# Third layer's attention: one group of value products per quad, maxima ahead of the copy, and a 3 + 2 split of the turned chunks

## The edit

`SPLIT` goes from 2 to 3, so VectorE copies three turned chunks of 128 columns and ScalarE the other two in one instruction (all 128 rows of the last one, too). All 20 products of a quad are made in one go at every fourth unit. VectorE takes the maxima of unit u+2 before it copies the turned chunks of unit u. ScalarE copies a pair's sums two units earlier.

```diff
-    SPLIT = 2
+    SPLIT = 3
...
-                    def sums(turn, quad, chunks):
+                    def sums(turn, quad):
...
-                        for c in chunks:
+                        for c in range(CH):
...
-                    SUMMED = ((0, 1), (2,), (3,), (4,))
...
                         for u in range(U):
                             ahead(scores, turn, u + 2, last)
                             turn_probs(turn, u)
-                            if u >= 4:
-                                sums(turn, u // 4 - 1, SUMMED[u % 4])
-                            elif not first:
-                                sums(turn - 1, QUADS - 1, SUMMED[u % 4])
+                            if u >= 4 and u % 4 == 0:
+                                sums(turn, u // 4 - 1)
+                            elif u == 0 and not first:
+                                sums(turn - 1, QUADS - 1)
...
-                        nc.scalar.copy(out[:, SPLIT:NT, :], ps[:, 5, 0:(NT - SPLIT) * P].rearrange("p (c n) -> p c n", n=P))
-                        nc.scalar.copy(out[0:CTX, NT, :], ps[0:CTX, 5, (NT - SPLIT) * P:(CH - SPLIT) * P]).then_inc(act_took, 1)
+                        nc.scalar.copy(out[:, SPLIT:CH, :],
+                                       ps[:, 5, 0:(CH - SPLIT) * P].rearrange("p (c n) -> p c n", n=P)).then_inc(act_took, 1)
...
-                            if u == PU + 3:
+                            if u == PU + 1:
                                 take_sums(turn, 0)
-                            elif u == 3 and not first:
+                            elif u == 1 and not first:
                                 take_sums(turn - 1, 1)
...
                         for u in range(U):
+                            ahead(row_max, turn, u + 2, last)
                             copy_first(turn, u)
-                            ahead(row_max, turn, u + 2, last)
```

More of the change, by code:

```diff
@@ L1768, in turn_probs @@
                                 ins.then_inc(turned, 1)
-                    def sums(turn, quad, chunks):
+                    def sums(turn, quad):
                         pair, i = quad // PQ, quad % PQ
                         n = b * BU + turn * U + quad * 4 + 3
[L1773 to L1779, removed]
-                        for c in chunks:
+                        hold(pe, dve_took, 1 + n + 1)
+                        hold(pe, act_took, 1 + n + 1)
+                        if i == 0:
+                            hold(pe, v_placed, b * HP + turn * 2 + pair + 1)
+                            hold(pe, taken, b * HP + turn * 2 + pair + 1)
+                        for c in range(CH):
                             n = P if c < NT else CTX
@@ L1786, in sums @@
                                                        stop=(c == CH - 1), tile_position=(0, j * D))
-                        if CH - 1 in chunks:
-                            ins.then_inc(summed, 1)
+                        ins.then_inc(summed, 1)
                     def turn_inverse(turn, pair):
@@ L1820, in body @@
                         if last:
-                            sums(turn, QUADS - 1, range(CH))
+                            sums(turn, QUADS - 1)
                             turn_inverse(turn, 1)
```

## The computation

```python
def _L2_xattn_ref(image_embeds, latents, ...):   # (4, 77, 128), (4, 512, 128)
    x, l = layer_norm(image_embeds, ...), layer_norm(latents, ...)
    q = l @ Wq
    k, v = jnp.split(jnp.concatenate([x, l], axis=1) @ Wkv, 2, axis=-1)
    q, k, v = (to_heads(q), to_heads(k), to_heads(v))          # 16 heads of 64
    w = jnp.einsum('bhqd,bhkd->bhqk', q * scale, k * scale)    # 512 x 589 keys
    w = jax.nn.softmax(w, axis=-1)
    out = jnp.einsum('bhqk,bhkd->bhqd', w, v)
    return out.transpose(0, 2, 1, 3).reshape(B, S_lat, INNER) @ Wo
```

## The kernel as it stood

| what | value |
|---|---|
| device time, median of three | 2169.49 us |
| device time of the profiled execution | 2168.51 us |
| its span in the trace | 2166.6 us |
| stretch of this layer's attention | about 857 to 1517 us |
| TensorE busy, and granted clock, 1218.0 to 1302.9 us | 84.9 of 84.9 us, 1.00 |
| VectorE, ScalarE busy in the same 84.9 us | 47.1 us, 68.6 us |
| from one first-chunks copy to the one eight units later (1234.45, 1251.43, 1268.40, 1285.38, 1302.37) | 16.98 us |
| ScalarE copy of two turned chunks, and of the last one (77 rows) | 0.37 us, 0.26 us |
| ScalarE cast of queries, copy of a pair's sums | 0.62 us, 0.59 us |
| four turns of the widened inverses on TensorE, start to the next scores | 0.38 us |

### Its profile

The page is one execution under the profiler, slowest core; times in us unless marked ns, Lnnn a source line. Parts: engine busy times, 40 slices in busy tenths (PEclk is TensorE's granted clock), DMA queues, the critical chain, the costliest instruction groups (busy, mean ns, idle before and its releaser), DMA issues. The chain is left out here.

```text
span 2166.6 us, 43325 instructions
## 1 busy us (share of the span) xinstructions
PE 1844.3 (85%) x13052; PEld 1269.1 (59%) x13052; DVE 1263.8 (58%) x2891; ACT 1154.5 (53%) x2497; POOL 632.8 (29%) x552
## 2 busy tenths in 40 slices
PE   5689899789797887999999999999689699997452
PEld 4557556678787783665666566566455433334452
DVE  5633477348787856555554654655588677774221
ACT  4123355156554646785785785777257256664121
POOL 2000010147765743332232331332111311110333
PEclk9879899699999998999999999999799789999597
DMA  2200000000000000000000000000200000000101
GB/s 93 109 1 0 0 1 1 1 1 1 1 1 1 1 1 1 2 1 2 2 1 3 1 1 2 2 1 1 106 1 1 1 1 1 2 1 1 48 13 55
DMA packets 18757, 25.03 MB, mean 12 GB/s; under 512 B 1995, under 2 KB 15759, under 8 KB 17807
## 3 DMA queue, kind: packets, MB, share of 16 engines
q1 hardware_dynamic: 17551, 20.65, 2.8%
q0 software_dynamic: 1024, 2.10, 0.3%
HBM read 17.64 MB, written 5.11 MB: 10 GB/s over the span
## 5 line engine op out<-in xcount | busy, mean ns | idle before, releaser
L1350 POOL TENSOR_TENSOR l1f_sums<-l1f_sim 128x2048 f32<-128x2048 f32 x64 | 238.3, 3734 | 136.3 <-DVE l1f_chosen L1497 120.5
L1383 PE MATMUL ps<-l1f_diagonal,l1f_chosen 128*128 128x128 f32 x2048 | 239.9, 278 | 23.7 <-DVE l1f_chosen L1497 15.3
L1383 PEld LDWEIGHTS ps<-l1f_diagonal,l1f_chosen 128*128 128x128 f32 x2048 | 236.1, 194 | 33.1 <-DVE l1f_chosen L1497 17.5
L1940 DVE COPY l2x_probsT<-ps 128x256 f32<-128x256 f32 x256 | 108.7, 425 | 238.0 <-PE ps L1766 237.4
L1869 ACT ACTIVATE product_keys<-ps,l2x_neg_max 128x589 f32<-128x589 f32 x256 | 193.1, 754 | 64.0 <-DVE l2x_neg_max L1934 59.4
L1934 DVE TENSOR_REDUCE l2x_neg_max<-ps 128x1 f32<-128x589 f32 x256 | 194.6, 761 | 11.3 <-PE ps L1751 11.3
L2491 DVE TENSOR_REDUCE l3f_neg_max<-ps 128x2 f32<-128x1024 f32 x128 | 156.4, 1226 | 67.1 <-PE ps L2373 66.8
L1676 POOL TENSOR_TENSOR l2x_q_low<-early_experts,l2x_q_high 64x512 fp32r<-64x512 f32 x128 | 162.4, 1268 | 107.0 <-ACT l2x_q_high L1843 92.6
L1783 PE MATMUL ps<-l2x_probsT,product_keys 128*64 128x256 f32 (+1 forms) x1280 | 192.0, 398 | 1.0 <-ACT l2x_probsT L1878 1.0
L1766 PE MATMUL ps<-ident,product_keys 128*128 128x128 f32 (+1 forms) x1280 | 190.0, 278 | 1.3 <-ACT product_keys L1869 1.3
L1497 DVE SCALAR_TENSOR_TENSOR l1f_chosen<-l1f_sums,l1f_top,ps 128x1024 f32<-128x1024 f32 x128 | 157.6, 1273 | 34.8 <-ACT ps L1444 34.0
(11 more groups left out here) (432 smaller groups left out, 3481.8 us busy)
## 6 DMA issues: line engine op xcount, KB each, us to landing
early_experts<-in_l0f_w SPq DMA_DIRECT2D x2, 1024.0 KB
early_experts<-in_l3f_w SPq DMA_DIRECT2D x1, 2048.0 KB, 7.7
product_keys<-in_l3f_w SPq DMA_DIRECT2D x1, 2048.0 KB, 12.8
sorted_rows<-zeros SPq DMA_DIRECT2D x1, 1472.0 KB, 16.7
l3m_rows<-sorted_rows SPq DMA_DIRECT2D x4, 320.0 KB, 4.4
product_keys<-in_l1f_wq SPq DMA_DIRECT2D x1, 1024.0 KB, 7.1
product_keys<-in_l1f_wqT SPq DMA_DIRECT2D x1, 1024.0 KB, 9.1
sorted_y<-l3m_y SPq DMA_DIRECT2D x2, 512.0 KB, 3.2
```

The costliest lines, as they stand in the source:

```text
L1350: nc.gpsimd.tensor_tensor(sums[:, n % SUM_SLOTS].rearrange("p h (i j) -> p h i j", i=K), sim[:, t % 2, h:h + 2, :].unsqueeze(3).broadcast_ ...
L1383: ins = nc.tensor.matmul(TURNED[:, c * P:(c + 1) * P], chosen[:, n % CHOSEN_SLOTS, h % 2, c * P:(c + 1) * P], diagonal[:, t % 2, h, :], st ...
```

## Forecast, written ahead of the run

TensorE was taken to bound the stage. Grouping's 67 us was expected to be lost to waits: 40 us more over 32 periods, less some 1 us a batch, net about +33 us, so 2202 us (range 2160 to 2225).

## Measured

Change in run time: +1.6%.

The kernel after takes 2204.05 us (median of 4 runs, 2200.61 to 2205.65), 34 us more than before: the ratio is 1.0158, with a 95% interval of 1.0145 to 1.0171. Its profiled execution has a span of 2202.6 us, 36.0 us more than before. The last addition of a batch (VectorE, once in each of the four) stands at 1004.2 us for the first batch and at 1529.5 for the last in the trace before, and at 1013.2 and 1566.3 after: 175.1 us a batch against 184.4. The last of these additions stands 36.8 us later, of which 1.6 us were there when the stage began (first scores at 855.35 and 856.98 us), so 35 us of the loss arise in this stage.

What follows compares the result with a forecast made beforehand.

Steps and rivals of the forecast that it cites:

- TensorE gets back 1.05 us a quad, 67 us in all: One group of 20 products costs TensorE some 2.53 us in place of 3.57: 1.05 us a quad, 64 times, 67 us.
- The bare units fall back on the loops: A quad's other three units, without products: loop through maxima and exponentials takes 2.9 us for two, TensorE needs 2.36.
- VectorE's copy would grow from 0.42 to 0.56 us and delay the turns: Turned chunks, one buffer: VectorE's copy grows from 0.42 to about 0.56 us, behind the maxima; 1.5 us a unit.
- ScalarE's casts and its copy of the sums hold up the exponentials: ScalarE's four casts and copy of the sums (0.62 and 0.59 us each) fall into product-free units, delaying exponentials.
- The sum: Eight units 18.2 us against 16.98, times 32: 40 us more; first units 1 us a batch faster; net about +33.
- The way to the other side: Waits overlap with the 2.5 us product group, most of 67 us stays; with half, 2136 us; chance of faster 0.2.

## Looking back

### Why the prediction was right

The way was forecast rightly; that the time came within 2 us is in part luck, as the point on the sum shows. The main cause of the measured 34 us: with a quad's 20 value products in one go, TensorE's three other units of the quad come so close together that they run into the loops through VectorE and ScalarE, where TensorE was busy without a gap before, and ScalarE's small extra work stands in these loops. The regrouping alone, put into the kernel before, took 2206.3 us against 2169.1 (ratio 1.0168, 1.0151 to 1.0185), and eight units went from 16.98 to 18.16 us; the rest of the change without the regrouping took 2163.9 us.

- **TensorE gets back 1.05 us a quad, 67 us in all.** The 1.05 us holds, the 67 is a little high: the kernel before already makes the last quad of each batch in one go, so 60 quads are regrouped and not 64, which is 63 us. The forecast took 0.11 us a product and 0.35 us for each start of a group from units with eight, four and no products. In the trace after, a unit's turns begin at 1272.03 us and the next scores at 1275.05, 3.02 us with 0.50 us of turns: the group of 20 costs 2.52 us, where 2.53 were forecast. With ScalarE's extra work, the maxima, the exponentials and the copies all cut to 8 columns the kernel took 2113.0 us and eight units 15.43 us in place of 16.98, so three quarters of the 2.10 us of two quads show once hardly anything holds TensorE up. The price of a group lies where TensorE goes over from the 128-column turns to the 64-column products and back: in the trace before, the weight load stands idle for 0.16 us as products begin and for 0.39 us before the scores that follow. The Trainium skill, "TensorEngine Tiling (Array Packing)", section Key Properties, says that changing the tiling mode drains TensorE; these idle times agree with it.
- **The bare units fall back on the loops.** The forecast put the loop of scores, maxima and exponentials at 2.9 us for two units and the one through the turned chunks at 1.5 us a unit, where TensorE alone needs 1.18. After, a batch's first units, with no products between, follow each other in 1.57 us on average (scores at 1229.92, 1231.67, 1233.22 and 1234.62), against 1.79 before. With ScalarE's extra work cut to 8 columns the kernel took 2172.0 us and eight units 17.05: these loops alone eat the saving. With the maxima cut as well it took 2160.3 us, so the maxima alone don't do it; the exponentials and the copies were not cut one by one.
- **VectorE's copy would grow from 0.42 to 0.56 us and delay the turns.** It takes 0.55 us, and TensorE waits 24.4 us for it ahead of the turns. In itself it costs nothing: with the products spread over the units again, this copy and this order gave 2163.9 us, 5 us better than before.
- **ScalarE's casts and its copy of the sums hold up the exponentials.** They do, and they make nearly all of the loss: cut to 8 columns of 512 they bring the kernel from 2204.1 to 2172.0 us, level with the 2169.1 before. Putting the copy of the sums two units later, with nothing left out, brings it to 2189.7 us, since a copy of 0.59 us and a cast of 0.61 us then no longer stand together between the turned chunks' copy and the exponential that TensorE waits for.
- **The sum.** Eight units at 18.2 us were forecast; the trace has 18.23. The forecast then counted the difference, 1.25 us, 32 times, eight a batch, 40 us, took off 1 us a batch for the first units and came, with an allowance, to 33 us, 2202 us in all. The 1 us holds: with the products spread and all else as after, a batch's scores take 1.1 us less. The term that was too high is the 40 us: six such periods in the middle of a batch (its 13th to its 61st unit) take 6.9 us more (108.85 against 101.91), the rest of its units 0.6 us more, so that a batch's scores take 7.5 us more and not 9, and all four 30 us and not 36. The other 5 us are a term that the forecast didn't have: the three steps between batches took 44.7 to 45.3 us in place of 43.4, each with about 3.4 us at the lower clock level (1.2 GHz). The two nearly cancel, and that part of the agreement is luck. Before each of these falls TensorE had idle gaps all through the batch, busy for some 17 to 18 us in 20. The traces of this stage in which it was busy almost without a gap (the kernel before, the one with the products spread again, the one with all the other engines' work cut) have no such stretch, and the five others have two or three each. So the stretches seem to come with the gaps; no run varied that alone.
- **The way to the other side.** Waits that fall together with the product group were to save half of the 67 us. They fall together in part only: VectorE and ScalarE do stand idle for 1.7 to 2.6 us around each group. It is argued from the program, and no run tried it, that they have too little stored work to fill this time, as two units' scores are all that is ahead and the turned chunks have one buffer.

### What to carry to other kernels

A saving on the busiest engine is worth the distance to the next loop, not its own size: here TensorE's 63 us shrank to nothing, since the loops through the other engines needed about as long, and then turned into a loss where ScalarE's small extra work stood in them. Work in small parts between the units of a loop can hide the loop's latency even where each part has a price of its own (here 0.35 us); before gathering it, follow one period by start times, with every extra instruction of the half-idle engines at its place, and count how many such periods really run. A busy share of 50%, as ScalarE's here, does not show that its work is in time where it is needed.

### What the runs showed of the hardware that was not expected

Cutting columns cuts far less than the share. At 8 columns the maxima still took 0.17 us (0.77 with 589), the exponentials 0.27 us plus 0.19 for the read of their sums (0.75 plus 0.19), and ScalarE's copy of two chunks 0.17 us (16 columns, 0.37 with 256). So the kernel with all of this cut still had loops long enough to cost TensorE a few waits of 0.2 us. The row maxima themselves took 761 ns each where they followed the copy of the turned chunks and 771 ns in the order of after. It goes with the order or the split and not with the grouping: it is 761 ns with the grouping alone and 772 with the rest alone. No run looked for the reason.
